# Another order for the products of a pair in the second phase of a GNN + low-rank FFN kernel

## The chip, the cores and the metric

The kernel runs on one core of one Trainium2 chip. The metric is the device time of one execution in microseconds (us). TensorE is PE in the profile (its weight loads are PEld), VectorE is DVE, ScalarE is ACT, GpSimd is POOL, and SyncE (SP) issues most DMAs.

## The reference

x is 10000 x 1024 in f32, with 5000 edges. Two residual stages follow one another:

```python
x = x + gnn(layernorm(x))      # h = xn @ W.T + b, then a normalised sum over edges and self
x = x + ffn(layernorm(x))
# ffn: base_out   = x @ base_W.T + base_b                      1024 -> 1024
#      shared_out = (x @ shared_A.T) @ shared_B.T              rank 16
#      gate       = softmax(x @ router_W.T + router_b)         6 experts, top 2 kept, renormalised
#      routed_out = sum_e gate_e * (x @ routed_A[e].T) @ routed_B[e].T   rank 16 each
```

## The kernel before, in words

**Phases.** The rows are cut into 79 tiles of 128. The first phase makes `h` for all tiles and stores it. The second phase, which starts in its steady form about 1005 us into the span, takes a first tile alone and then 39 pairs of tiles (`PAIRS2`). `pipeline` (line 150) writes pairs 0 to 3 and the last three out as straight code and runs pairs 4 to 35 in a hardware loop whose body holds four pairs (`DEEP`). Every engine has its own program with the same loop.

**Numbers.** A 1024 x 1024 product of a pair of tiles is done in seven products of half-size blocks, as in Strassen-Winograd, instead of eight. The left operands of the blocks are A11, A12, A21, A22 and the sums S1 to S4; the right operands are B11, B21, B22 and T1 to T4. Every operand is split into a high and a low f32r part, so a product (`product2`, line 1484) is 12 matmuls: for each of four k, hi x hi, hi x lo and lo x hi, each 128x512.

**Banks.** `first_bank` (two), `second_bank` (one), `third_bank` (two) and `narrow_bank` (one) are PSUM banks of 512 f32. S1 x T1 opens `third_bank`, and S4 x B22 is later added on top of it. A11 x B11 opens `first_bank`; ACT copies it to `second_bank` (`begin_second2`), where S2 x T2, S3 x T3 and A22 x T4 are added one after the other. Between these additions DVE reads the bank into the row sums `acc` (`weighed_sum`, line 2118, one STT; `added_bank`, line 2126, one TT). Each reading raises `f_ok`, and PE waits for the right count before it adds the next product: S3 x T3 waits for F_C12A, S4 x B22 for F_C22 (before the change), A22 x T4 for F_C22A (before the change).

**Low rank.** `narrow` (line 1496) multiplies the pair by the 118 narrow columns (rank rows and router logits) in 24 matmuls. ACT copies the result out (`narrow_out`), PE turns it to rows (`narrow_to_rows`, line 1510), DVE picks the experts (`choose`, lines 2066 to 2090, 16 small operations) and scales the hidden values (`hidden`), PE turns these back to columns (`hidden_to_columns`, line 1519), ACT makes their high part (`hidden_high`) and DVE their low part (`hidden_low`, line 2106). Then `low` (line 1526) adds three matmuls per result block to the banks.

**Order on PE for a pair, before.** S1 x T1; narrow_to_rows; S2 x T2; transpose_a of the next pair; A12 x B21; hidden_to_columns; S3 x T3; wait for the hidden parts; low twice; A11 x B11 of the next pair; transpose_b of the next pair; A22 x T4; low; S4 x B22; low; narrow of the next pair.

**Order on DVE for a pair, before.** y_low of S4; choose; weighed_sum of the second bank (F_C12A); hidden; statistics of a coming tile; y_low of A11; the tile's scale and shift (lines 2047, 2049, after a power on POOL); hidden_low; weighed_sum of the second bank (F_C22A); added_bank of the third bank (F_C22); weighed_sum of the first bank (F_C11); the next pair's four sums; weighed_sum of the second bank (F_C21); y_low of S1, A21, A12, A22; statistics, y_low of S2, scale, y_low of S3; at the start of the next step the added_bank of the third bank (F_C12).

**Order on ACT for a pair.** narrow_out; normalise one tile (line 1235); high part of S4; exponent; y11 and its high part; a copy of A12; normalise the other tile, which waits for the shift of line 2049; hidden_high; then the next pair's A21 copy and high parts, and the copy of A11 x B11 into the second bank. All waits are in program order on each engine; `y_done` counts the products in PE's order, and `y_product_at` (line 466) gives a product's count.

Of the kernel before, what the change touches and what calls it, by code (L numbers as in the profile page):

```python
# [41 lines left out]
PAIRS2 = (TILES - 1) // 2  # L42
# [13 lines left out]
A11, S1, S2, A12, S3, A22, S4, A21 = range(8)  # L56
B11, T1, T2, B21, T3, T4, B22 = range(7)
# [11 lines left out]
F_C12A, F_C22A, F_C22, F_C11, F_C21, F_C12 = range(1, 7)  # L69
# [92 lines left out]
def gnn_ffn(nc, x, src, dst, w_t, b, base_t, b_low, router_b, out, deg_dram, spill_dram):  # L162
# [5 lines left out]
    with ExitStack() as ctx:  # L168
# [297 lines left out]
        def y_product_at(p, n):  # L466

            if n == A11:
                return 5 if isinstance(p, int) and p == 0 else 7 * p + 3
            more = n > S3 and not (isinstance(p, int) and p + 1 == PAIRS2)  # L470
            return 7 * p + 5 + n + more

        def y_at(p, n):

# [2 lines left out]
        def f_at(p, v):  # L477

            return 6 * p + 2 + v
# [851 lines left out]
        def _(pe):  # L1331
# [148 lines left out]
            def ready(p, n):  # L1480
                pe.wait_ge(y_hi_ok, y_at(p, n))
                pe.wait_ge(y_lo_ok, y_at(p, n))
# [13 lines left out]
            def narrow(nt):  # L1496

                ps = narrow_bank[0:HCOLS, 0:nt * P]
                for k in range(KB):
                    hi, lo = (row_hi, row_lo) if k < 4 else (right_hi, right_lo)  # L1500
                    m_hi, m_lo = hi[:, 0:nt, k % 4, :], lo[:, 0:nt, k % 4, :]
                    nc.tensor.matmul(ps, narrow_hi[:, k, :], m_hi, start=(k == 0), stop=False,
                                     skip_group_check=True)
                    nc.tensor.matmul(ps, narrow_lo[:, k, :], m_hi, start=False, stop=False,
                                     skip_group_check=True)
                    last = nc.tensor.matmul(ps, narrow_hi[:, k, :], m_lo, start=False,
                                            stop=(k == KB - 1), skip_group_check=True)
                last.then_inc(narrow_done, 1)

            def narrow_to_rows(p, nt):  # L1510
                pe.wait_ge(narrow_t_ok, p + 2)
                for t in range(nt):
                    at = 2 * P + t * HCOLS
                    last = nc.tensor.transpose(narrow_bank[:, at:at + HCOLS],
                                               narrow_t[:, t * P:(t + 1) * P],
                                               ident[0:HCOLS, 0:HCOLS])
                last.then_inc(narrow_back, 1)

            def hidden_to_columns(p, nt):
                pe.wait_ge(hs_ok, p + 2)  # L1520
                for t in range(nt):
                    last = nc.tensor.transpose(narrow_bank[0:KLOW, t * P:(t + 1) * P],
                                               hs[:, t, :], ident[:])
                last.then_inc(hst_done, 1)
# [29 lines left out]
            def hidden_ready(p):  # L1554
                pe.wait_ge(hs_hi_ok, p + 2)
                pe.wait_ge(hs_lo_ok, p + 2)
# [29 lines left out]
            split("low")  # L1586
            low(first_bank[1][:], 0, 0)
            low(third_bank[1][:], 0, 1)
            ready(0, A22)
            narrow(2)  # L1590

            def step(s):
                p, q = s.pair(0), s.mod(0, 2)
                ready(p, S1)
                if s.has(-2):
                    pe.wait_ge(f_ok, f_at(s.pair(-2), F_C12))
                elif s.has(-1):
                    pe.wait_ge(f_ok, 2)
                product2(third_bank[q][:], S1, T1, True)
                narrow_to_rows(p, 2)  # L1600
                ready(p, S2)
                pe.wait_ge(y_begun, p + 2)
                if not s.has(-1):
                    split(T2)
                product2(second_bank[:], S2, T2, False)
                if s.has(1):
                    transpose_a(s.pair(1), ((y21_ok, p + 1), (y_lo_ok, y_at(p, A22))))
                product2(first_bank[q][:], A12, B21, False)
                hidden_to_columns(p, 2)
                ready(p, S3)  # L1610
                pe.wait_ge(f_ok, f_at(p, F_C12A))
                if not s.has(-1):
                    split(T3)
                product2(second_bank[:], S3, T3, False)
                hidden_ready(p)
                if not s.has(-1):
                    split("step")
                low(second_bank[:], 1, 1)
                low(first_bank[q][:], 0, 0)
                if s.has(1):  # L1620
                    ready(s.pair(1), A11)
                    if s.has(-1):
                        pe.wait_ge(f_ok, f_at(s.pair(-1), F_C11))
                    else:
                        pe.wait_ge(f_ok, 1)
                    product2(first_bank[1 - q][:], A11, B11, True)
                    transpose_b(s.pair(1))
                pe.wait_ge(f_ok, f_at(p, F_C22A))
                if not s.has(-1):
                    split(T4)  # L1630
                product2(second_bank[:], A22, T4, False)
                low(second_bank[:], 1, 2)
                ready(p, S4)
                pe.wait_ge(f_ok, f_at(p, F_C22))
                product2(third_bank[q][:], S4, B22, False)
                low(third_bank[q][:], 0, 1)
                if s.has(1):
                    ready(s.pair(1), A22)
                    narrow(2)

            pipeline(pe, step, PAIRS2 - 1)

# [1 line left out]
        def _(dve):  # L1644
# [489 lines left out]
            def sums2(p, last):  # L2134

                dve.wait_ge(y21_ok, p + 1)
                dve.wait_ge(zb_done, 2 * p + 2)
                nc.vector.tensor_tensor(y_raw[S1], bt[1][:], y_raw[A21], ALU.add) \
                    .then_inc(y_sum_ok, 1)
                dve.wait_ge(y_sum_ok, 4 * p + 1)  # L2140
                nc.vector.tensor_tensor(y_raw[S2], y_raw[S1], y11[:], ALU.subtract) \
                    .then_inc(y_sum_ok, 1)
                nc.vector.tensor_tensor(y_raw[S3], y11[:], y_raw[A21], ALU.subtract) \
                    .then_inc(y_sum_ok, 1)
                dve.wait_ge(y_sum_ok, 4 * p + 2)
                dve.wait_ge(y12_ok, p + 1)
                if last is not None:
                    dve.wait_ge(y_lo_ok, y_at(last, S4))
                nc.vector.tensor_tensor(ys4[:], y_raw[A12], y_raw[S2], ALU.subtract) \
                    .then_inc(y_sum_ok, 1)  # L2150
                dve.wait_ge(y_sum_ok, 4 * p + 4)

            def lows(p):
                y_low(p, S1, y_raw[S1])
                y_low(p, A21, y_raw[A21])
                y_low(p, A12, y_raw[A12])
                y_low(p, A22, bt[1][:])
# [27 lines left out]
            def step(s):  # L2185
                p, q = s.pair(0), s.mod(0, 2)
                if s.has(-1):
                    b = Pair(s.k, s.q - 1)
                    added_bank(b, 0, 1, third_bank[1 - q][:], F_C12A, (low_done, 4 * p + 2))
                if not s.has(0):  # L2190
                    return
                y_low(p, S4, ys4[:])
                choose(p, 2)
                weighed_sum(s.acc(0, 0), s.tile(0, 0), 1, second_bank[:],
                            (y_done, y_product_at(p, S2)))
                hidden(p, 2)
                if s.has(1):
                    pair_statistics(s, 1, 1)
                    y_low(s.pair(1), A11, y11[:])
                    acc_scales(s.tile(1, 1))  # L2200
                hidden_low(p, 2)
                weighed_sum(s.acc(0, 1), s.tile(0, 1), 1, second_bank[:], (low_done, 4 * p + 3))
                added_bank(s, 1, 1, third_bank[q][:], F_C22A, (y_done, y_product_at(p, S1)))
                weighed_sum(s.acc(0, 0), s.tile(0, 0), 0, first_bank[q][:], (low_done, 4 * p + 4))
                if s.has(1):
                    sums2(s.pair(1), p)
                weighed_sum(s.acc(0, 1), s.tile(0, 1), 0, second_bank[:], (low_done, 4 * p + 5))
                if s.has(1):
                    lows(s.pair(1))
                    if s.has(2):  # L2210
                        pair_statistics(s, 2, 0)
                    y_low(s.pair(1), S2, y_raw[S2])
                    if s.has(2):
                        acc_scales(s.tile(2, 0))
                    y_low(s.pair(1), S3, y_raw[S3])
# [39 lines left out]
```

## Time and profile before

| | |
|---|---|
| Median of 3 runs | 2184.48 us (2183.88 to 2186.34) |
| Profiled execution | 2182.27 us |
| Its span | 2180.5 us |
| Mean granted TensorE clock | 0.968 of full |
| PE busy | 1986.5 us (91%) |
| DVE busy | 1473.3 us (68%) |
| ACT busy | 900.9 us (41%) |
| POOL busy | 917.8 us (42%) |

The span is the time from the first to the last instruction of the profiled execution; the other 1.8 us lie around it. A busy PE is not PE at full speed: its granted clock can halve, and its matmuls then take nearly twice as long while they still count as busy. An engine is idle before an instruction for the time in square brackets, and the name behind `<-` is what ended that wait. Consecutive matmuls overlap in the records, so the distance between starts tells the pace.

### The profile page before, as it was taken

The numbers are of one execution on the slowest core, as the hardware profiler recorded it, in microseconds if no ns is written. First come the engines' busy times: TensorE is split into PE (matmuls) and PEld (weight loads), VectorE is DVE, ScalarE is ACT, GpSimd is POOL, SyncE is SP. The second block draws the span as 40 slices with busy tenths as digits, with TensorE's granted clock in tenths as the row PEclk, the third lists the DMA queues.
The fourth block names the chain that finished last, engine by engine and source line by source line (L and its number), as shares of the span: only waits on it lengthen the run. The fifth ranks groups of instructions, "written<-read, shape, count | busy, mean of one in ns | idle before, by whom it ended". The sixth has DMA issues, their size and how long they took to land.

```text
span 2180.5 us, 31608 instructions
## 1 busy us (share of the span) xinstructions
PE 1986.5 (91%) x9583; PEld 1627.0 (75%) x9583; DVE 1473.3 (68%) x3525; ACT 900.9 (41%) x1533; POOL 917.8 (42%) x954
## 2 busy tenths in 40 slices
PE   7999999999999999638999999999989999899999
PEld 6777777777778788426777787777777777777777
DVE  6878888787776666536666665666656666566665
ACT  4455555555555555423333333333333333333332
POOL 1703444444335200154555445454445444544540
PEclk9999999999999999868999999999999999999999
DMA  6524445454444443742333332333223323333321
GB/s 252 187 102 166 171 172 179 157 193 150 172 126 165 124 166 126 249 106 59 86 96 88 91 93 73 87 90 97 76 77 89 96 76 85 84 93 83 80 65 49
DMA packets 148959, 260.20 MB, mean 119 GB/s; under 512 B 56077, under 2 KB 75357, under 8 KB 148822
## 3 DMA queue, kind: packets, MB, share of 16 engines
q1 hardware_dynamic: 99478, 237.85, 30.4%
q0 software_dynamic: 49344, 20.85, 7.6%
q8 instruction: 46, 0.75, 0.2%
q14 instruction: 91, 0.75, 0.1%
HBM read 273.80 MB, written 129.74 MB: 185 GB/s over the span
## 4 chain that ended last, share of the span: by engine, by line
issue 51%; POOL 27%; PE 10%; DVE 5%; ACT 3%; DMA 2%; POOLq 1%; DVEq 0%; SPq 0%; ACTq 0%
POOL acc L828 14%; POOL piece L797 2%; POOL counted L764 2%; POOL pw L899 2%; POOL counts L778 2%; POOL xpw L706 2%; POOL tick_pool L681 2%; POOL slots L785 1%; DVE xn L1817 1%; PE bo L1488 1%; PE bo L1337 1%; PE bo L1490 1%; PE bo L1492 1%; PE bo L1339 1%; PE bo L1341 1%
## 5 line engine op out<-in xcount | busy, mean ns | idle before, releaser
L828 POOL DMA_INDIRECT acc<-h_rows,row_now x312 | 494.1, 1584 | 111.5 <-issue 111.2
L1348 PE MATMUL bo<-wr_hi,left_hi 128*128 128x512 f32 x1008 | 403.7, 401 | 17.5 <-issue 10.5
L1352 PE MATMUL bo<-wr_hi,left_lo 128*128 128x512 f32 x1008 | 394.9, 392 | 0.0
L1350 PE MATMUL bo<-wr_lo,left_hi 128*128 128x512 f32 x1008 | 394.6, 391 | 0.0
L706 POOL TENSOR_TENSOR xpw<-xpin,neg_half 128x1 f32<-128x1 f32 x79 | 72.7, 921 | 506.1 <-DVE xpin L1659 506.1
L1488 PE MATMUL bo<-wr_hi,sum_hi 128*128 128x512 f32 x624 | 252.0, 404 | 0.0
L1492 PE MATMUL bo<-wr_hi,sum_lo 128*128 128x512 f32 x624 | 246.0, 394 | 0.0
L1490 PE MATMUL bo<-wr_lo,sum_hi 128*128 128x512 f32 x624 | 245.8, 394 | 0.0
L1348 PEld LDWEIGHTS bo<-wr_hi,left_hi 128*128 128x128 f32 x1008 | 190.5, 189 | 67.7 <-issue 31.2
L899 POOL TENSOR_TENSOR pw<-pin,neg_half 128x1 f32<-128x1 f32 x79 | 75.0, 949 | 370.2 <-DVE pin L2034 370.0
L1352 PEld LDWEIGHTS bo<-wr_hi,left_lo 128*128 128x128 f32 x1008 | 190.2, 189 | 40.5
L1350 PEld LDWEIGHTS bo<-wr_lo,left_hi 128*128 128x128 f32 x1008 | 190.8, 189 | 36.6
L981 ACT ACTIVATE un<-xn,xshift,xscale 128x1024 f32<-128x1024 f32 x79 | 98.3, 1244 | 269.4 <-issue 269.4
L1235 ACT ACTIVATE z_half<-acc,shift,scale 128x512 f32<-128x512 f32 x158 | 119.6, 805 | 126.4 <-DVE shift L2049 126.4
L2123 DVE SCALAR_TENSOR_TENSOR acc<-acc,dis,bo 128x512 f32<-128x512 f32 x158 | 117.7, 745 | 63.3 <-PE bo L1532 62.2
L1492 PEld LDWEIGHTS bo<-wr_hi,sum_lo 128*128 128x128 f32 x624 | 118.0, 189 | 25.9
L1490 PEld LDWEIGHTS bo<-wr_lo,sum_hi 128*128 128x128 f32 x624 | 118.3, 190 | 21.8
L1488 PEld LDWEIGHTS bo<-wr_hi,sum_hi 128*128 128x128 f32 x624 | 118.0, 189 | 21.9
L1528 PE MATMUL bo<-bl_hi,hs_hi 113*128 113x512 f32 x158 | 70.3, 445 | 69.3 <-DVE hs_lo L2106 68.2
L1488 PE MATMUL bo<-wr_hi,right_hi 128*128 128x512 f32 x320 | 131.8, 412 | 0.1
L1278 ACT ACTIVATE row_raw<-bt 128x512 f32<-128x512 f32 x39 | 23.3, 598 | 255.3 <-PE bt L1538 255.3
L1492 PE MATMUL bo<-wr_hi,right_lo 128*128 128x512 f32 x320 | 125.0, 391 | 0.0
(229 smaller groups left out, 4373.5 us busy)
## 6 DMA issues: line engine op xcount, KB each, us to landing
xn<-x SPq DMA_DIRECT2D x79, 512.0 KB, 4.4
r_rows<-xn SPq DMA_DIRECT2D x79, 512.0 KB, 2.7
acc<-r_rows SPq DMA_DIRECT2D x79, 512.0 KB, 4.3
out<-acc SPq DMA_DIRECT2D x79, 512.0 KB, 3.1
h_rows<-hrow SPq DMA_DIRECT2D x144, 256.0 KB, 2.2
acc<-h_rows,row_now POOLq DMA_INDIRECT x312, 3.8
wr_raw<-w_t SPq DMA_DIRECT2D x16, 256.0 KB, 6.2
piece<-base_t SPq DMA_DIRECT2D x64, 64.0 KB, 4.2
```

The source lines that it names most:

```text
L706: nc.gpsimd.tensor_tensor(xpw[t % 2][:], xpin[t % 2][:], neg_half[:, 0:1], ALU.pow) \
L828: nc.gpsimd.indirect_dma_start(to[:], None, h_dram, bass.IndirectOffsetOnAxis(ap=at, axis=0), bounds_check=NPAD - 1, oob_is_err=False, com ...
L899: nc.gpsimd.tensor_tensor(pw[:], pin[:], neg_half[:, 0:1], ALU.pow) \
L981: nc.scalar.activation(un[:], xn[t % 6][:], ACT.Identity, bias=xshift[t % 2][:], scale=xscale[t % 2][:]) \
L1235: ins = nc.scalar.activation(z_half[v][:], acc[a][:, half(v)], ACT.Identity, bias=shift[:], scale=scale[:])
L1348: nc.tensor.matmul(ps, left_hi[n][:, k, :], wr_hi[n][:, k, :], start=False, stop=False, skip_group_check=True)
L1350: nc.tensor.matmul(ps, left_hi[n][:, k, :], wr_lo[n][:, k, :], start=False, stop=False, skip_group_check=True)
L1352: last = nc.tensor.matmul(ps, left_lo[n][:, k, :], wr_hi[n][:, k, :], start=False, stop=(k == 3), skip_group_check=True)
L1488: nc.tensor.matmul(ps, y_hi[n][:, k, :], wr_hi[w][:, k, :], start=(begins and k == 0), stop=False, skip_group_check=True)
L1490: nc.tensor.matmul(ps, y_hi[n][:, k, :], wr_lo[w][:, k, :], start=False, stop=False, skip_group_check=True)
L1492: last = nc.tensor.matmul(ps, y_lo[n][:, k, :], wr_hi[w][:, k, :], start=False, stop=(k == 3), skip_group_check=True)
L2123: nc.vector.scalar_tensor_tensor(av, av, dis[:, bass.ds(t, 1)], bank, ALU.mult, ALU.add).then_inc(f_ok, 1)
```

## The change

It touches only the second phase, and no instruction is added or dropped.

- PE: `narrow` of a pair moves from the end of the step before to behind S1 x T1; S2 x T2 comes ahead of narrow_to_rows instead of behind it; hidden_to_columns moves from ahead of S3 x T3 to behind it; S4 x B22 moves from behind A22 x T4 to ahead of the wait for the hidden parts.
- DVE: the third bank (S1 x T1) is now read by the weighed_sum that raises F_C22A, placed ahead of hidden_low, and S4 x B22 waits for it. The second bank after the low-rank rows is added behind it (F_C22), and A22 x T4 waits for that. y_low of S1 goes inside the next pair's sums, and the y_lows of A21, A12 and A22 go ahead of the weighed_sum of F_C21.
- `y_product_at` follows the new order of products.

```diff
@@ y_product_at
             if n == A11:
-                return 5 if isinstance(p, int) and p == 0 else 7 * p + 3
-            more = n > S3 and not (isinstance(p, int) and p + 1 == PAIRS2)
-            return 7 * p + 5 + n + more
+                return 5 if isinstance(p, int) and p == 0 else 7 * p + 4
+            if n == S4:
+                return 7 * p + 10
+            last = isinstance(p, int) and p + 1 == PAIRS2
+            return 7 * p + 12 - last if n == A22 else 7 * p + 5 + n
@@ PE
             low(third_bank[1][:], 0, 1)
-            ready(0, A22)
-            narrow(2)
 ...
                 product2(third_bank[q][:], S1, T1, True)
-                narrow_to_rows(p, 2)
+                ready(p, A22)
+                narrow(2)
                 ready(p, S2)
                 pe.wait_ge(y_begun, p + 2)
                 if not s.has(-1):
                     split(T2)
                 product2(second_bank[:], S2, T2, False)
+                narrow_to_rows(p, 2)
                 if s.has(1):
                     transpose_a(s.pair(1), ((y21_ok, p + 1), (y_lo_ok, y_at(p, A22))))
                 product2(first_bank[q][:], A12, B21, False)
-                hidden_to_columns(p, 2)
                 ready(p, S3)
                 pe.wait_ge(f_ok, f_at(p, F_C12A))
                 if not s.has(-1):
                     split(T3)
                 product2(second_bank[:], S3, T3, False)
+                hidden_to_columns(p, 2)
+                ready(p, S4)
+                pe.wait_ge(f_ok, f_at(p, F_C22A))
+                product2(third_bank[q][:], S4, B22, False)
                 hidden_ready(p)
 ...
-                pe.wait_ge(f_ok, f_at(p, F_C22A))
+                pe.wait_ge(f_ok, f_at(p, F_C22))
                 if not s.has(-1):
                     split(T4)
                 product2(second_bank[:], A22, T4, False)
                 low(second_bank[:], 1, 2)
-                ready(p, S4)
-                pe.wait_ge(f_ok, f_at(p, F_C22))
-                product2(third_bank[q][:], S4, B22, False)
                 low(third_bank[q][:], 0, 1)
-                if s.has(1):
-                    ready(s.pair(1), A22)
-                    narrow(2)
@@ DVE, sums2 and lows
                 nc.vector.tensor_tensor(y_raw[S2], y_raw[S1], y11[:], ALU.subtract) \
                     .then_inc(y_sum_ok, 1)
+                y_low(p, S1, y_raw[S1])
 ...
             def lows(p):
-                y_low(p, S1, y_raw[S1])
@@ DVE, step
                     acc_scales(s.tile(1, 1))
+                weighed_sum(s.acc(0, 1), s.tile(0, 1), 1, third_bank[q][:],
+                            (y_done, y_product_at(p, S1)))
                 hidden_low(p, 2)
-                weighed_sum(s.acc(0, 1), s.tile(0, 1), 1, second_bank[:], (low_done, 4 * p + 3))
-                added_bank(s, 1, 1, third_bank[q][:], F_C22A, (y_done, y_product_at(p, S1)))
+                added_bank(s, 1, 1, second_bank[:], F_C22A, (low_done, 4 * p + 3))
                 weighed_sum(s.acc(0, 0), s.tile(0, 0), 0, first_bank[q][:], (low_done, 4 * p + 4))
                 if s.has(1):
                     sums2(s.pair(1), p)
+                    lows(s.pair(1))
                 weighed_sum(s.acc(0, 1), s.tile(0, 1), 0, second_bank[:], (low_done, 4 * p + 5))
                 if s.has(1):
-                    lows(s.pair(1))
```

## Rows read from the trace of the kernel before

**Rows 1.** PE's waits from 1005 to 2160 us (total us, times, longest).

```profile
PE bo L1528 <- DVE hs_lo L2106: 68.2, 37, 2.9
PE bo L1522 <- DVE hs L2098: 13.0, 7, 2.2
```

**Rows 2.** Busy time per stretch; 38 stretches, each from one narrow_to_rows to the next.

```profile
core 0: us, PE busy (x) PEld busy (x) DVE busy (x) ACT busy (x) POOL busy (x), PEclk, DMA share, GB/s
1034.23:1062.85 28.62, 27.50 (x142) 22.73 (x140) 19.44 (x52) 10.42 (x19) 15.17 (x16) 1.00 0.34 92
...
1483.44:1517.07 33.63, 29.37 (x141) 23.86 (x140) 20.37 (x53) 10.35 (x19) 15.47 (x16) 0.95 0.30 80
1517.07:1547.85 30.78, 29.00 (x142) 23.89 (x140) 19.54 (x52) 10.42 (x19) 15.34 (x16) 0.94 0.32 86
...
1856.63:1888.67 32.04, 27.71 (x142) 22.73 (x141) 20.28 (x53) 10.35 (x19) 15.84 (x16) 1.00 0.29 81
...
sum 1153.38, PE 1071.12 PEld 883.26 DVE 738.82 ACT 394.12 POOL 560.55; mean PE 28.19 PEld 23.24 DVE 19.44 ACT 10.37 POOL 14.75
```

**Rows 3.** PE in order of time, one step: start, duration, line, tiles, idle before.

```profile
1517.07 0.37 PE L1514 MATMUL bo<-ident,narrow_t 118*128 118x118 f32 x2
1517.20 0.48 PE L1488 MATMUL bo<-wr_hi,sum_hi 128*128 128x512 f32 x1
...
1520.06 1.04 PE L1538 MATMUL bt<-ident,z_half 128*128 128x128 f32 x8
1520.85 0.48 PE L1488 MATMUL bo<-wr_hi,right_hi 128*128 128x512 f32 x1
...
1523.68 0.38 PE L1522 MATMUL bo<-ident,hs 128*113 128x128 f32 x2
...
1528.60 0.47 PE L1528 MATMUL bo<-bl_hi,hs_hi 113*128 113x512 f32 x1 [1.78 <-DVE hs_lo L2106]
```

**Rows 4.** DVE in order of time, the same step.

```profile
1517.54 0.16 DVE L2066 TENSOR_TENSOR lg<-bo,rb_rows 128x12 f32<-128x12 f32 x1
...
1521.56 0.75 DVE L2123 SCALAR_TENSOR_TENSOR acc<-acc,dis,bo 128x512 f32<-128x512 f32 x1
...
1525.94 0.16 DVE L2049 SCALAR_TENSOR_TENSOR shift<-mv,scale 128x1 f32<-128x1 f32 x1
...
1528.03 0.42 DVE L2106 TENSOR_TENSOR hs_lo<-bo,hs_hi 113x256 fp32r<-113x256 f32 x1 [1.93 <-ACT hs_hi L1258]
```

**Rows 5.** PE ahead of that step: transpose_b, first of narrow, first of S1.

```profile
1503.57 1.04 PE L1538 MATMUL bt<-ident,z_half 128*128 128x128 f32 x8
...
1511.39 0.35 PE L1502 MATMUL bo<-row_hi,narrow_hi 128*118 128x256 f32 x1
...
1514.30 0.39 PE L1488 MATMUL bo<-wr_hi,sum_hi 128*128 128x512 f32 x1
```

**Rows 6.** DVE in the same stretch: low parts of S1, A22 and S2.

```profile
1508.76 0.68 DVE L2114 TENSOR_TENSOR sum_lo<-sum_raw,sum_hi 128x512 fp32r<-128x512 f32 x1
...
1510.56 0.68 DVE L2114 TENSOR_TENSOR right_lo<-bt,right_hi 128x512 fp32r<-128x512 f32 x1
...
1513.09 0.68 DVE L2114 TENSOR_TENSOR sum_lo<-sum_raw,sum_hi 128x512 fp32r<-128x512 f32 x1
```

**Rows 7.** DVE at one return of the loop, ahead of that pair's choose.

```profile
1484.10 0.69 DVE L2132 TENSOR_TENSOR acc<-acc,bo 128x512 f32<-128x512 f32 x1 [2.39 <-issue]
...
1486.22 0.69 DVE L2114 TENSOR_TENSOR sum_lo<-ys,sum_hi 128x512 fp32r<-128x512 f32 x1 [1.43 <-issue]
```

**Rows 8.** Three more of PE's waits, in order of time.

```profile
1491.83 0.47 PE L1522 MATMUL bo<-ident,hs 128*113 128x128 f32 x2 [1.63 <-DVE hs L2098]
...
1559.43 0.47 PE L1528 MATMUL bo<-bl_hi,hs_hi 113*128 113x512 f32 x1 [1.85 <-DVE hs_lo L2106]
...
1932.14 0.77 PE L1528 MATMUL bo<-bl_hi,hs_hi 113*128 113x512 f32 x1 [2.89 <-DVE hs_lo L2106]
```

**Rows 9.** PE's wait ahead of the first pair's narrow.

```profile
997.22 0.54 PE L1502 MATMUL bo<-row_hi,narrow_hi 128*118 128x256 f32 x1 [5.22 <-DVE right_lo L2114]
```

## The prediction, made before the changed kernel was run

> **What bounds the kernel now.** I read the waits of PE first, then the busy time per step, then one step of PE and of DVE side by side. The change touches only the second phase, so only what lies behind 1005 us counts. There PE is the bound: each of the 38 steps between two narrow_to_rows has 27.4 to 27.5 us of PE work at the full clock (27.50 in the first row) and takes 28.6 us or more [rows 2]. What is left is one wait of PE per step for the low part of the hidden values, 68.2 us over 37 times, and a second one at the returns of the loop, 13.0 us over 7 times [rows 1]. The third loss is the clock: 17 of the 38 stretches show a PEclk of 0.94 or 0.95 and their PE busy time is 29.0 instead of 27.45, so a fall from 2.4 to 1.2 GHz costs 1.55 us [rows 2].
>
> The side-by-side rows say what the wait hangs on. Take the start of narrow_to_rows, 1517.07, as zero. DVE begins choose at +0.47, weighed_sum of S2 x T2 at +4.49, the scale chain ends with the shift at +8.87; ACT normalises behind it (1.5 us of work), makes the high hidden part, and DVE's low part runs from +10.96 [rows 4]. PE reaches the same point with its work at about +9.45 and starts low at +11.53 [rows 3]. So the wait is set by a serial DVE chain that begins at narrow_to_rows and has nothing to do with hidden_to_columns, which stands at +6.61.
>
> **The change part by part.** No instruction is added; the cost is in where PE meets that chain.
>
> Up to narrow_to_rows nothing moves in time. Before, from transpose_b to the end of narrow was A22 x T4, low, S4 x B22, low, narrow: 1503.57 to 1514.30, 10.73 us, then S1 x T1 2.77 [rows 5, 3]. After, S1 x T1 takes the place of S4 x B22, and S2 x T2 that of S1 x T1: the same lengths. Are its operands there? With transpose_b at the same time, y_low of S1 comes right behind S2's sum and ends by about 1507.4, against a need at 1508.6; the two sums behind it and A21, A12, A22 end by about 1510.4, against 1511.4; S2's low part ends at 1513.77 as before (the order of DVE behind it does not change), against 1514.3 [rows 6, 5]. The copy into the second bank needs F_C21, now behind the lows, about 1511.1 + 0.7: in time by 2.5 us. All hidden; the smallest cover is 0.5 us for S2. Narrow's own wait of 0.07 us (A22's low part ended at 1511.24, narrow began at 1511.39) goes.
>
> S3 x T3 meets a new wait. It still needs the weighed_sum of S2 x T2, which is behind choose: start +4.49, 0.75 long, and about 0.15 until PE starts (low part ended 1528.45, PE at 1528.60 [rows 4, 3]): +5.4. PE now has only transpose_a (0.79) and A12 x B21 (2.83) in between [rows 3] and is there at +3.75. It waits 1.6 us. Where the tile work starts choose a little earlier this is 1.2.
>
> S4 x B22 meets a second one, and this is the one that counts. It needs F_C22A, and the weighed_sum that raises it stands on DVE behind hidden, statistics, y_low of A11 and the scale chain, because the edit puts it there: shift starts at +8.87, the sum starts 0.13 later, 0.75 long, 0.15 to PE: S4 x B22 at +9.9. S3 x T3 and hidden_to_columns are through at +8.35, so PE waits 1.55 us again. Its 2.86 us then end at +12.76. The hidden parts are ready at +11.4 as before, so low waits for nothing, but starts at +12.75 instead of +11.53. Queued behind the waiting S4 x B22 are low, the next A11 x B11 and transpose_b, from which the next pair's sums and its choose come, so the delay is carried round. Less 0.07 for narrow's wait and a little at the restart of low (0.31 to its second matmul instead of 0.23): **1.15 us more per step**. Both ends: 1.0, if the semaphores pass in 0.05 us as in the loop-edge wait, and 1.3. Over 38 steps 43.7 us (38 to 49). In the other steps both times hang on the same shift, so the difference stays.
>
> The wait at the loop's return: DVE stops 2.39 and 1.43 us for issue [rows 7] and choose begins 3.39 instead of 0.47 behind narrow_to_rows (1486.83 against 1483.44). The whole chain is 2.9 later before and after; PE waits 4.4 us ahead of S3 x T3 instead of 1.63 and 2.63 in two places. No change beyond the 1.15.
>
> The clock. What do shorter waits bring? After 1005 us the timeline of PE has 15 waits up to 1.63 us (1.04 to 1.63, the longest is the first of rows 8), and none is followed by a fall. Of 30 waits of 1.69 and over, 17 are. Two of the 17 came at the loop's return ahead of the second wait of the step, which swallowed them: 32.04 is a return without a fall, 33.63 one that pays for it [rows 2]. So falls cost 15 x 1.55 = 23.3 us now. In the changed kernel, by the sums above and the profile's way of measuring (0.15 less), most steps have waits of 1.1 to 1.5 us, under that line, and 2.8 us of products between them. What stays: every fourth step S4's wait is only 0.2 shorter than low's wait before, which was 1.85 to 2.89 there [rows 8]; eight such steps, six in ten with a fall, 7.4 us. And eight returns of the loop with 4.4 us of idle: a fall there lands on S3 x T3, ahead of S4's wait, which swallows most of it; I put 0.4 each, 3.2 us.
>
> Here a rule speaks against the gain. The rows show falls only behind waits of 1.69 us and over [rows 8, 2]. The Trainium skill (TensorE: Matmul & The Clock Gate, "A second HAM failure mode: psum-queue depth-cycling") says that frequent micro-idles between groups of matmuls are enough to make the clock oscillate, and the change makes two such idles of one. By the rows the sum has 10.6 us of falls left; by that rule it would have one fall a step (the second rival below).
>
> Prologue and end. Before, PE waits 5.22 us for A22's low part ahead of the first narrow, and that narrow runs at half clock (0.54 for its first matmul against 0.35) [rows 9, 5]. After, S1 x T1 fills most of that wait, since its low part is ready 3.6 us earlier; I get narrow at 997.1 at full clock, ready to end at 1000.0, S2 x T2 to 1003.2, and narrow_to_rows at 1003.3 instead of 1005.65: -2.4 (if the clock still falls there, between -2.4 and +2.8). In the last pair S2 x T2 is ahead of zero (-2.86), S3 waits 1.9 since no transposes are there, and A22 x T4 0.1 more for its bank: -0.8.
>
> **Sum.** 43.7 - 23.3 + 7.4 + 3.2 - 2.4 - 0.8 = +27.8 us on the profiled execution's 2182.27 (span 2180.5 and 1.8 around it): 2210.1. The median of the runs shown is 2.2 above that execution, so I forecast 2212 us.
>
> **The rivals.**
> 1. *The products hide it as the order suggests* (other side). If F_C22A were raised before PE has done S3 x T3, S4 x B22 would not wait; low would start at +11.5 as before, and the falls would go: 2184.5 - 23.3 + 3.2 (returns) - 3.2 = 2161. It decides at the point where the shift starts earlier than +7.3; the shift starts at +8.87 here, and in no step before 8.1 by the timeline, and the sum is behind it in program order. 7%.
> 2. *The clock falls in every step.* Two waits per step, S4's on the path: 37 x 1.55 = 57.4 instead of 10.6, so 2259. For: the two waits are close together, and a fall in S4's part delays everything. Against: 15 short waits without one. 10%.
> 3. *Little happens.* The per-step loss is 0.6 or less and equals the falls that go: 2212 - 38 x 0.6 = 2189 and, with no fall left at all, 2184. For it the two semaphores and DVE's restart would both have to be faster than any row. 5%.
> 4. The forecast: 78%. Its own bounds: no falls left at all 2201.5; per-step 1.0, 2206; 1.3 and falls in two of three steps, about 2236. Added together at their ends about 2195 to 2240.
>
> **How the numbers follow.** A change under 0.2% (4.4 us) can't be told from none. Faster: rival 1, 7%. Same: rival 3 mostly, 5%. Slower: the forecast, rival 2 and the rest, 88%. The range for 8 in 10 is 2194 to 2240: it leaves rivals 1 and 2 and half of rival 3 out.
>
> **What would show it right or wrong.** In the changed profile, PE's waits should name S3 x T3 (weighed_sum of L2123, 1.1 to 1.5 us) and S4 x B22 (the same line, 1.1 to 1.5, more in every fourth step), and no wait of low for the hidden low part. A stretch between narrow_to_rows without a fall should be 29.7 to 30.4 us instead of 28.6 to 29.3, and a loop return 33.2 instead of 32.04. Stretches with PEclk under 1.00 should drop from 17 to about a dozen, mostly at returns. DVE's wait for the hidden high part should be shorter, since weighed_sum fills it. The forecast is wrong if S4 x B22 starts without a wait, if a wait of under 1.6 us is followed by a fall, or if S2 x T2 or S1 x T1 waits for a low part (then it is slower still).

## The result, and the profile after

The changed kernel takes **2202.8 us** (median of 4 runs, 2199.6 to 2203.5) against 2185.4 for the kernel before (2183.9 to 2187.3, 4 runs on the same chip). The ratio is 1.0076, with a 95% interval of 1.0059 to 1.0094. So it is slower by 0.8%, in the forecast's direction, 9 us below its 2212 and inside its range. The profiled execution took 2203.0 us, its span 2201.2; the mean granted clock rose from 0.968 to 0.972. Two words are used below: a *fall* is a stretch of time at the lower level of the granted clock, which shows as a PEclk under 1.00, and a *return* is the step in which the hardware loop goes back to its first pair; there are seven.

The engines' line of the page:

```profile
PE 1980.1 (90%) x9583; PEld 1625.4 (74%) x9583; DVE 1476.4 (67%) x3525; ACT 903.3 (41%) x1533; POOL 921.6 (42%) x954
```

PE's waits from 1000 us to the end (total us, times, longest):

```profile
PE bo L1490 <- DVE acc L2122: 107.0, 68, 4.6
PE bo L1490 <- issue: 1.2, 1, 1.2
```

The wait of each step for the hidden low part [rows 1] is gone. In its place PE waits 68 times for a weighed_sum (L2122), always ahead of a product (L1490). The same step as in [rows 3] looks like this on PE (L1516 is narrow_to_rows, L1540 transpose_a, L1524 hidden_to_columns, L1530 low):

```profile
1525.81 0.37 PE L1516 MATMUL bo<-ident,narrow_t 118*128 118x118 f32 x2
1526.01 1.04 PE L1540 MATMUL bt<-ident,z_half 128*128 128x128 f32 x8
1526.81 0.48 PE L1490 MATMUL bo<-wr_hi,right_hi 128*128 128x512 f32 x1
...
1531.14 0.50 PE L1490 MATMUL bo<-wr_hi,sum_hi 128*128 128x512 f32 x1 [1.32 <-DVE acc L2122]
...
1534.02 0.38 PE L1524 MATMUL bo<-ident,hs 128*113 128x128 f32 x2
...
1535.63 0.50 PE L1490 MATMUL bo<-wr_hi,sum_hi 128*128 128x512 f32 x1 [1.23 <-DVE acc L2122]
...
1538.48 0.39 PE L1530 MATMUL bo<-bl_hi,hs_hi 113*128 113x512 f32 x1
```

And on DVE, as in [rows 4] (first of choose, sum of S2 x T2, shift, sum of S1 x T1, hidden low part):

```profile
1526.31 0.16 DVE L2065 TENSOR_TENSOR lg<-bo,rb_rows 128x12 f32<-128x12 f32 x1
...
1530.34 0.75 DVE L2122 SCALAR_TENSOR_TENSOR acc<-acc,dis,bo 128x512 f32<-128x512 f32 x1
...
1534.72 0.16 DVE L2048 SCALAR_TENSOR_TENSOR shift<-mv,scale 128x1 f32<-128x1 f32 x1
1534.83 0.75 DVE L2122 SCALAR_TENSOR_TENSOR acc<-acc,dis,bo 128x512 f32<-128x512 f32 x1
...
1536.81 0.42 DVE L2105 TENSOR_TENSOR hs_lo<-bo,hs_hi 113x256 fp32r<-113x256 f32 x1 [1.24 <-ACT hs_hi L1260]
```

With narrow_to_rows as zero: choose +0.50, sum of S2 x T2 +4.53, S3 x T3 +5.33, shift +8.91, sum of S1 x T1 +9.02, S4 x B22 +9.82, low +12.67. DVE's chain is where it was; low comes 1.14 us later. The hidden low part is ready at +11.4 and nobody waits for it.

Some of the 38 stretches between narrow_to_rows, and their sum, as in [rows 2] (length, busy times, PEclk third from the end):

```profile
1034.08:1063.63 29.55, 27.51 (x141) 22.93 (x140) 19.44 (x52) 10.41 (x19) 15.19 (x16) 1.00 0.34 90
...
1432.48:1462.74 30.26, 27.63 (x141) 22.92 (x140) 19.54 (x52) 10.49 (x19) 15.26 (x16) 1.00 0.32 86
...
1492.67:1525.81 33.14, 29.01 (x142) 24.06 (x140) 20.48 (x53) 10.37 (x19) 15.45 (x16) 0.95 0.30 80
1525.81:1555.99 30.18, 27.63 (x142) 22.93 (x140) 19.59 (x52) 10.55 (x19) 15.17 (x16) 1.00 0.33 88
...
1931.54:1966.06 34.52, 30.30 (x141) 24.93 (x140) 19.52 (x52) 10.48 (x19) 15.64 (x16) 0.90 0.30 78
...
sum 1175.46, PE 1067.30 PEld 885.46 DVE 742.75 ACT 396.67 POOL 561.66; mean PE 28.09 PEld 23.30 DVE 19.55 ACT 10.44 POOL 14.78
```

Nine stretches show a PEclk under 1.00 instead of 17: the seven returns of the loop and two ordinary steps. Four of the returns and one of the two steps show 0.90 instead of 0.95: about twice as much time at the lower level. A straight step went from 28.62 to 29.55 us; ordinary steps of the loop without a fall took 28.9 to 29.3 us before and take 29.9 to 30.6 now.

The spans differ by 20.7 us. The 38 stretches make +22.1 (1175.46 against 1153.38); the first of them begins at 1004.36 instead of 1005.65, -1.3; what follows the last is 0.1 shorter.

### The profile page after: what moved, and what is told of

It reads as the page before. It is cut to its first block, busy times and chain, and to the rows that moved or that the text cites. A ratio compares the mean times of both kernels' runs of the same rounds, so it can differ in the third digit from the quotient of the medians.

```text
span 2201.2 us, 31600 instructions
## 1 busy us (share of the span) xinstructions
PE 1980.1 (90%) x9583; PEld 1625.4 (74%) x9583; DVE 1476.4 (67%) x3525; ACT 903.3 (41%) x1533; POOL 921.6 (42%) x954
## 4 chain that ended last, share of the span: by engine, by line
issue 54%; POOL 28%; PE 6%; DVE 6%; ACT 2%; DMA 2%; POOLq 1%; DVEq 0%; SPq 0%; ACTq 0%
POOL acc L830 15%; POOL piece L799 2%; POOL counted L766 2%; POOL pw L901 2%; POOL counts L780 2%; POOL tick_pool L683 2%; POOL xpw L708 2%; POOL slots L787 1%; DVE xn L1816 1%; PE bo L1339 1%; PE bo L1341 1%; PE bo L1343 1%; DMA r_rows<-xn 1%; DVE xst L1654 1%; DVE left_lo L1830 1%
## 5 line engine op out<-in xcount | busy, mean ns | idle before, releaser
L1490 PE MATMUL bo<-wr_hi,sum_hi 128*128 128x512 f32 x624 | 260.8, 418 | 111.5 <-DVE acc L2122 108.8
L1492 PE MATMUL bo<-wr_lo,sum_hi 128*128 128x512 f32 x624 | 251.8, 403 | 0.0
L1494 PE MATMUL bo<-wr_hi,sum_lo 128*128 128x512 f32 x624 | 251.2, 403 | 0.0
L1490 PEld LDWEIGHTS bo<-wr_hi,sum_hi 128*128 128x128 f32 x624 | 121.5, 195 | 157.5 <-DVE acc L2122 114.0
L1280 ACT ACTIVATE row_raw<-bt 128x512 f32<-128x512 f32 x39 | 23.3, 598 | 277.5 <-PE bt L1540 277.5
L1490 PE MATMUL bo<-wr_hi,right_hi 128*128 128x512 f32 x320 | 132.3, 413 | 0.1
L2131 DVE TENSOR_TENSOR acc<-acc,bo 128x512 f32<-128x512 f32 x78 | 53.2, 682 | 108.6 <-PE bo L1534 91.9
L1492 PE MATMUL bo<-wr_lo,right_hi 128*128 128x512 f32 x320 | 124.9, 390 | 0.0
```

Of the source, the lines that this page charges most:

```text
L1490: nc.tensor.matmul(ps, y_hi[n][:, k, :], wr_hi[w][:, k, :], start=(begins and k == 0), stop=False, skip_group_check=True)
L1492: nc.tensor.matmul(ps, y_hi[n][:, k, :], wr_lo[w][:, k, :], start=False, stop=False, skip_group_check=True)
L1494: last = nc.tensor.matmul(ps, y_lo[n][:, k, :], wr_hi[w][:, k, :], start=False, stop=(k == 3), skip_group_check=True)
L2131: nc.vector.tensor_tensor(av, av, bank, ALU.add).then_inc(f_ok, 1)
```

## The experiments

Each changed run was timed beside the kernel before on the same chip; the ratios are to that kernel. The theory that they test: the cost is the place of the weighed_sum of S1 x T1 on DVE, behind the scale chain, which S4 x B22 waits for; PE's order as such is nearly indifferent.

### 1. The sum of S1 x T1 at the start of the step

```diff
-F_C12A, F_C22A, F_C22, F_C11, F_C21, F_C12 = range(1, 7)
+F_C22A, F_C12A, F_C22, F_C11, F_C21, F_C12 = range(1, 7)
@@ DVE, step
+                weighed_sum(s.acc(0, 1), s.tile(0, 1), 1, third_bank[q][:],
+                            (y_done, y_product_at(p, S1)))
                 y_low(p, S4, ys4[:])
                 choose(p, 2)
 ...
-                weighed_sum(s.acc(0, 1), s.tile(0, 1), 1, third_bank[q][:],
-                            (y_done, y_product_at(p, S1)))
                 hidden_low(p, 2)
```

> The changed kernel with one edit: DVE's weighed_sum of the third bank (S1 x T1, F_C22A) goes from behind the scale chain to the start of the step, ahead of y_low of S4. Theory (S4 x B22 waits because of that sum's place on DVE, and the delay is carried round): the wait of S4 x B22 goes, low starts 11.6 us behind narrow_to_rows instead of 12.67, limited by the hidden low part again; a step without a fall takes 29.1 instead of 30.2, S3 x T3's wait of 1.3 stays, falls only at the returns of the loop. 2169 us (2158 to 2178), faster than both. Rival A (the moved narrow and the moved S2 x T2 cost the time by themselves): the step stays at 29.9 or more, 2195 to 2203. Rival B (the clock is what counts, two waits a step): more falls than in the changed kernel, 2185 or above.

Measured: 2172.2 us (2167.8 to 2173.3), ratio 0.9907 (0.9876 to 0.9938). PE's waits behind 1000 us:

```profile
PE bo L1490 <- DVE acc L2122: 69.9, 38, 5.4
PE bo L1530 <- DVE hs_lo L2105: 11.8, 26, 1.9
```

The stretches between narrow_to_rows, one step and the sum:

```profile
1542.56:1571.38 28.82, 27.63 (x141) 22.78 (x140) 19.46 (x52) 10.48 (x19) 15.34 (x16) 1.00 0.32 90
...
sum 1143.94, PE 1062.91 PEld 878.87 DVE 741.25 ACT 396.93 POOL 561.50; mean PE 27.97 PEld 23.13 DVE 19.51 ACT 10.45 POOL 14.78
```

The waits per step halve: 38 of the 68 stay, those ahead of S3 x T3, and low waits for the hidden low part again, mostly under a microsecond. Most ordinary steps take 28.8 to 29.5 us, two of them 29.8 and 30.4. One sum, moved on DVE into a gap in which DVE had waited 0.9 us for ACT anyway, turns the slower kernel into one faster than the kernel before. Rival A (the moved narrow and S2 x T2 cost the time by themselves, 2195 us or more) and rival B (more falls than before the edit; there are seven, all at returns) are out.

### 2. hidden_high ahead of the normalising, in the changed kernel

```diff
@@ ACT, step
                     first_row_right2(s.pair(1), y_product_at(p, A12))
-                    norm(s.tile(1, 1), s.acc(1, 1), (za_done, 2 * p + 6))
                 hidden_high(p, 2)
+                if s.has(1):
+                    norm(s.tile(1, 1), s.acc(1, 1), (za_done, 2 * p + 6))
```

> The changed kernel with one edit on ACT: hidden_high ahead of the normalising of the other tile. The hidden parts are ready 0.5 to 1.7 us earlier. Theory (in the changed kernel low waits for nothing and the hidden chain is off the path): no change, 2199 to 2206. Rival (the hidden chain still bounds low): steps shorten by up to 1.1 us, 2160 to 2175.

Measured: 2205.5 us (2203.2 to 2208.3), ratio 1.0072 (1.0043 to 1.0101), as the changed kernel itself. ACT now makes the high part ahead of its normalising (1537.53 and 1538.09 in one step), and nothing gets faster: the hidden chain is off the path there. The same edit is worth 100 us where it is on the path (experiment 4).

### 3. S4 x B22 back behind A22 x T4

```diff
                 product2(second_bank[:], S3, T3, False)
                 hidden_to_columns(p, 2)
-                ready(p, S4)
-                pe.wait_ge(f_ok, f_at(p, F_C22A))
-                product2(third_bank[q][:], S4, B22, False)
                 hidden_ready(p)
 ...
                 low(second_bank[:], 1, 2)
+                ready(p, S4)
+                product2(third_bank[q][:], S4, B22, False)
                 low(third_bank[q][:], 0, 1)
```

with the products' counts of the kernel before.

> The changed kernel with S4 x B22 put back behind A22 x T4; narrow behind S1 x T1, S2 x T2 ahead of narrow_to_rows and hidden_to_columns behind S3 x T3 stay. Theory (between narrow_to_rows and low PE has only transposes, A12 x B21 and S3 x T3 left against a chain of 11.5 us): low still starts at 11.5, the work behind it is 2.86 us longer, so a step without a fall takes 31.8, and the wait ahead of low is 3.0 us, so that most steps have a fall of 1.5: 2300 us (2262 without falls, 2320 with one in each step). So the move of S2 x T2 is worth minus 2.8 us a step and that of S4 x B22 plus 1.7. Rival A': the order of S2 and narrow is harmless, and S4 ahead is what costs: about 2185, as the kernel before.

Measured: 2278.6 us (2273.5 to 2281.6), ratio 1.0398 (1.0363 to 1.0433). PE's waits behind 1000 us:

```profile
PE bo L1528 <- DVE hs_lo L2102: 114.1, 38, 3.4
PE bo L1488 <- DVE acc L2119: 46.4, 38, 2.0
```

Two of the stretches, one with a fall, one without, and the sum:

```profile
1561.21:1594.74 33.53, 29.14 (x142) 24.07 (x140) 19.66 (x52) 10.51 (x19) 15.44 (x15) 0.95 0.29 78
...
1628.20:1659.78 31.58, 27.61 (x142) 22.93 (x140) 19.49 (x51) 10.44 (x19) 15.47 (x15) 1.00 0.27 68
...
sum 1249.07, PE 1087.68 PEld 900.37 DVE 744.31 ACT 395.68 POOL 564.65; mean PE 28.62 PEld 23.69 DVE 19.59 ACT 10.41 POOL 14.86
```

The wait ahead of low is 3.0 us, the step 31.6 without a fall and 33.5 with one. The two halves of the change work against each other, as expected: with all of it but the move of S4 x B22 a step without a fall loses 2.4 (29.2 to 31.6), and with S4 x B22 ahead of low it gets 1.4 back (30.2). That the 2.4 come from S2 x T2, which no longer fills the time between narrow_to_rows and low, is argued; the other moves were not taken back one by one. The median is 22 us under the 2300 expected. The number of falls isn't the reason: 24 stretches have one, and 2300 lies where about 25 would, by the expectation's own 2262 and 2320. The returns are: its 2262 adds some 2.6 us to every stretch, but the two returns without a fall took 31.99 and 32.28 us, no more than the 32.04 and 32.10 of the kernel before.

### 4. The ACT edit alone, on the kernel before

The diff is that of experiment 2.

> The kernel BEFORE with one edit on ACT: hidden_high ahead of the normalising of the other tile (line 1321 behind line 1322). Theory (the wait ahead of low was set by the chain choose, statistics, shift, normalise 1.5 us, hidden high, hidden low, and not by PE's order): the high part is ready 0.7 us behind hidden_to_columns, the low part right behind the shift, low starts at 9.65 instead of 11.53 behind narrow_to_rows; a step takes 27.5 instead of 29.2 (or 30.7 with a fall), a return of the loop about 30.2; waits too short for falls. 2095 us (2085 to 2120). Rival (the hidden values are late because hidden_to_columns is late): less than 10 us gained. Rival (DVE's own round from transposes to choose becomes the bound): step 28.3, 2125.

Measured: 2089.9 us (2088.6 to 2092.9), ratio **0.9541** (0.9512 to 0.9570). Once more, on another chip:

> The kernel before with the ACT edit alone once more, on the same chip as the two others: 2089.9 us was measured; 2086 to 2093 expected, so 4 to 8 us above the changed kernel with three edits.

2091.8 us (2088.6 to 2094.4), ratio 0.9565 (0.9541 to 0.9590). The timeline of ACT in one step of the kernel before, then the same of this one (the first run):

```profile
1523.88 0.60 ACT L1273 ACTIVATE right_raw<-bt 128x512 f32<-128x512 f32 x1 [1.93 <-PE bo L1492]
1526.21 1.52 ACT L1235 ACTIVATE z_half<-acc,shift,scale 128x512 f32<-128x512 f32 x2 [1.74 <-DVE shift L2049]
1527.64 0.36 ACT L1258 ACTIVATE hs_hi<-bo 113x256 fp32r<-113x256 f32 x1
```

```profile
1513.19 0.60 ACT L1273 ACTIVATE right_raw<-bt 128x512 f32<-128x512 f32 x1 [1.92 <-PE bo L1493]
1513.68 0.38 ACT L1258 ACTIVATE hs_hi<-bo 113x256 fp32r<-113x256 f32 x1
1515.60 1.52 ACT L1235 ACTIVATE z_half<-acc,shift,scale 128x512 f32<-128x512 f32 x2 [1.54 <-DVE shift L2050]
```

That step as a stretch:

```profile
1506.39:1533.63 27.24, 27.24 (x141) 22.75 (x140) 19.35 (x52) 10.43 (x19) 15.45 (x16) 1.00 0.36 96
```

ACT had sat idle for 1.74 us waiting for the shift while the hidden columns lay ready in PSUM, and then put 1.5 us of normalising ahead of a 0.36 us copy for which PE stood still. With the copy first, PE is busy for the whole 27.24 us of this step, and one stretch of 38 has a fall instead of 17. The wait that the change tried to cover with products could be taken away.

### 5. Both sums first

On top of experiment 1, the sum of S2 x T2 ahead of choose:

```diff
                 y_low(p, S4, ys4[:])
+                weighed_sum(s.acc(0, 0), s.tile(0, 0), 1, second_bank[:],
+                            (y_done, y_product_at(p, S2)))
                 choose(p, 2)
-                weighed_sum(s.acc(0, 0), s.tile(0, 0), 1, second_bank[:],
-                            (y_done, y_product_at(p, S2)))
```

> The changed kernel with two edits on DVE: the weighed_sum of the third bank at the start of the step, as in the first experiment, and the weighed_sum of S2 x T2 ahead of choose instead of behind it. No product of PE waits for a sum any more, and the chain to the hidden low part is 0.3 us shorter; all of PE's idle time of a step is one wait ahead of low, 1.6 to 1.9 us. Theory with the clock as the rows show it (waits of 1.3 and 0.4 a step have no falls, waits of 1.7 to 1.9 have them about every other time): steps without a fall 28.6 to 28.8 instead of 28.8 to 29.15, but some 12 of them with a fall: 2172 us (2160 to 2182), no better than with the one edit. Rival (the number of waits, not their length, brings the falls): one wait has fewer falls, 2155.

Measured: 2172.3 us (2168.3 to 2184.0, 10 runs), ratio 0.9930 (0.9903 to 0.9957). The forecast of no gain holds, though not quite by its own sum. Two stretches:

```profile
1516.61:1547.34 30.73, 28.87 (x142) 24.01 (x141) 19.47 (x52) 10.54 (x19) 15.14 (x16) 0.94 0.32 86
1547.34:1576.15 28.81, 27.26 (x142) 22.86 (x140) 19.50 (x52) 10.48 (x19) 15.30 (x16) 1.00 0.33 90
```

Each of the 31 ordinary steps has one wait, of 1.1 to 2.6 us, and four of them a fall, where experiment 1 has none outside the returns. I had expected a dozen; but 18 of the 31 waits were 1.63 us or less, and none of these was followed by a fall, while four of the 13 of 1.78 us and more were. So the rival's reading (number of waits, not length) isn't needed, though with waits that near to each other this run does not tell the two apart sharply. Two others do: experiment 3, with 24 falls at waits of 3.0 us, and experiment 8, whose ordinary steps have three waits of 0.9 to 1.6 us each and no fall at all.

### 6. All three edits on the changed kernel

> The changed kernel with both weighed_sums moved as above and hidden_high ahead of the normalising on ACT. Theory (PE's order is nearly indifferent once nothing on DVE or ACT stands in its way): a step takes PE's own work, 27.2 us, a return of the loop 30.2, as in the kernel before with the ACT edit alone: 2088 us (2080 to 2100). Rival (the changed order is better where the chains are short, since S4 x B22 covers the hidden parts at the returns too): 2075. Rival (the changed order costs something of its own): 2105 or more.

Measured: **2083.7 us** (2082.9 to 2084.7), ratio 0.9523 (0.9491 to 0.9554). Again, beside the run of experiment 4:

> The changed kernel with its three edits once more, on the same chip as the two others: 2083.7 us was measured; 2080 to 2088 expected.

2083.2 us (2080.7 to 2088.2), ratio 0.9528 (0.9503 to 0.9554). A return of the loop and an ordinary step, in the first run:

```profile
1446.59:1477.21 30.62, 27.91 (x141) 22.77 (x140) 20.90 (x54) 10.49 (x19) 15.57 (x16) 1.00 0.33 87
...
1504.26:1531.32 27.06, 27.06 (x142) 22.94 (x141) 19.44 (x52) 10.60 (x19) 15.91 (x16) 1.00 0.36 96
```

In all but three of the 31 ordinary steps PE is busy from end to end (in those three it waits 0.1 to 0.4 us), no stretch shows a fall, and this is the fastest version found: 0.4% below the kernel before with the ACT edit (2083.2 and 2091.8 on one chip), 5.4% below the change as made (2202.8, in runs of their own). Its returns cost 3.6 to 4.1 us above an ordinary step, where experiment 4's cost about 3.0: the rival's reason, S4 x B22 as cover at the returns, is not borne out. Of the 5.4 us between the two profiled spans of the first chip 3.1 lie in the 38 stretches, by ordinary steps of 27.05 instead of some 27.2 us, and 2.2 behind them. What is left at a return begins with DVE's stops for issue [rows 7]; that they cause all of it isn't shown.

### 7. The wait of S3 x T3 by itself

The sum of S1 x T1 first and hidden_high first, the sum of S2 x T2 behind choose as it was.

> The changed kernel with the weighed_sum of the third bank at the start of the step and hidden_high ahead of the normalising on ACT; the weighed_sum of S2 x T2 stays behind choose. Theory: S3 x T3 still waits 1.0 to 1.3 us for it and nothing else waits, so a step takes 28.45 to 28.7 us, without falls outside the returns: 2155 us (2148 to 2165). So the wait that the new order puts ahead of S3 x T3 is worth 1.3 us a step by itself. Rival (that wait is only slack): as the run with all three edits, 2090.

Measured: 2150.8 us (2147.7 to 2151.2), ratio 0.9825 (0.9792 to 0.9858). One stretch:

```profile
1564.57:1592.90 28.33, 27.34 (x142) 22.87 (x140) 18.03 (x49) 10.59 (x19) 15.18 (x16) 1.00 0.35 92
```

28.33 against 27.06 in experiment 6: the wait ahead of S3 x T3 is worth 1.27 us a step. At the returns it is worth more: 33.8 to 35.4 us, all with a fall, against 30.6 to 31.2 without one. In the changed kernel itself it should cost nothing in an ordinary step, since S4 x B22 waits behind it until +9.8 anyway, and the forecast counted only the second wait; this sum was not moved alone there.

### 8. The low parts back in their old order

The changed kernel with the low part of S1 behind the four sums and all of them behind the weighed_sum of F_C21.

> The changed kernel with the low parts back where they were on DVE: y_low of S1 behind the four sums, and all of them behind the weighed_sum of F_C21. Theory (the cover that I counted on): S1 x T1 needs its low part at 5.0 us behind transpose_b and gets it at 5.9, so it waits 0.9, and narrow, S2 x T2 and narrow_to_rows all come 0.9 later: 2237 us (2225 to 2245). Rival (there is slack on the way to choose): 2203.

Measured: 2233.4 us (2231.8 to 2235.3), ratio 1.0209 (1.0176 to 1.0243). PE's waits behind 1000 us:

```profile
PE bo L1490 <- DVE acc L2122: 98.8, 70, 3.5
PE bo L1490 <- DVE sum_lo L2113: 29.8, 32, 1.0
PE bo L1490 <- ACT sum_hi L1244: 5.1, 6, 0.9
```

A wait of 0.9 ahead of S1 x T1 appears (29.8 and 5.1 us over 38 times) and the run is some 31 us slower than the changed kernel was in its own runs. Ordinary steps of the loop take 31.0 to 31.6 us instead of 29.9 to 30.6. So this small part of the change was needed and did its work, and there is no slack between S1 x T1 and choose.

### 9. Two edits on the kernel before

hidden_high first, and the sum of S2 x T2 ahead of choose, with PE's order untouched.

> The kernel BEFORE (PE's order untouched) with two edits: hidden_high ahead of the normalising on ACT, and DVE's weighed_sum of S2 x T2 ahead of choose. Theory (once the chains are short PE's order matters only at the returns of the loop, where S2 x T2 behind narrow_to_rows covers more of DVE's late choose): ordinary steps at PE's own 27.1 us as with all three edits on the changed kernel, returns 29.9 instead of 30.6 to 31.2: 2075 us (2070 to 2084), 3 to 10 us below the changed kernel with three edits. Rival (the changed order is the better base): above it by 2 us or more.

Measured: 2167.6 us (2164.2 to 2169.4), ratio 0.9906 (0.9883 to 0.9928). This expectation missed by 93 us. Here PE's order does matter: S2 x T2 stands behind narrow_to_rows, so a sum ahead of choose holds choose back until that product is through. DVE in one step, in which narrow_to_rows starts at 1545.41:

```profile
1548.59 0.75 DVE L2124 SCALAR_TENSOR_TENSOR acc<-acc,dis,bo 128x512 f32<-128x512 f32 x1 [2.61 <-PE bo L1493]
1549.25 0.16 DVE L2067 TENSOR_TENSOR lg<-bo,rb_rows 128x12 f32<-128x12 f32 x1
```

And PE further on in it:

```profile
1553.61 0.47 PE L1523 MATMUL bo<-ident,hs 128*113 128x128 f32 x2 [1.43 <-DVE hs L2099]
```

Choose starts at +3.84 instead of +0.47, and hidden_to_columns waits (39 waits, 57.5 us). I had carried the edit over by its text and not by what is done when; the move of S2 x T2 is what makes room for it. The theory's second half, that PE's order is nearly indifferent, therefore does not hold in general: it held only between experiments 4 and 6, and experiments 3 and 9 are against it. One thing comes for free here: the returns take 29.8 to 30.2 us (one, with a fall, 30.9), hardly more than the ordinary steps of 29.6 to 30.2, though DVE stops for issue as long as ever (17.3 and 10.4 us over seven returns). In the ordinary step shown DVE waits 2.61 us for PE ahead of the sum; at the return that was looked at, the stops stand in place of that wait.

## Why the prediction was right

- **The mechanism** held at each of its steps. Both new waits stand where they were put, at +5.33 and +9.82 against the +5.4 and +9.9 of the sum; at each return there is one wait ahead of S3 x T3, of 4.1 to 4.6 us against the 4.4 put there; choose, the shift and the hidden parts did not move; low waits for nothing. Experiments 1 and 2 show that S4 x B22's sum is the cause: moved, the step drops by 1.0 to 1.4 us; the hidden chain, shortened, changes nothing.
- **"1.15 us more per step"** was 0.94, the mean over the 19 stretches that have a fall in neither kernel (29.55 against 28.62 and 30.26 against 29.33 are two of them, 0.93 each). Low is 1.14 later, where the sum had 1.22, since PE took up S4 x B22 0.05 us behind the end of the sum and not 0.15. Behind that 0.2 is won, where I had counted 0.07 and a little: in the step of 30.26 us 0.09 between low and transpose_b and 0.12 between transpose_b and the next narrow_to_rows. Over 38 steps that makes 35.7 instead of 43.7, so this term was 8.0 too large, more than the whole 7.1 us between the sum of +27.8 and the measured +20.7. The third rival (0.6 or less a step) is out.
- **The falls.** The reading of the waits' lengths (no fall behind any up to 1.63) held: in the changed kernel's 38 stretches no wait up to 1.93 us was followed by a fall. What the new falls and the longer returns add is 22.1 - 35.7 + 23.3 = 9.7 us against 10.6 forecast, but in another mix, so that this agreement is partly luck: four of the seven returns had a fall of about twice the time at the lower level, which the sum had not priced, and paid up to 1.7 more than the others (34.80 against 33.14) instead of 0.4; and only two ordinary steps have a fall instead of five, behind waits of 2.43 and 3.23 us.
- **The second rival**, a fall in every step from two short waits, got no support. The rule of the Trainium skill beside it (TensorE: Matmul & The Clock Gate, section "A second HAM failure mode: psum-queue depth-cycling", on micro-idles between groups of matmuls) did not show here at two waits a step of 0.95 to 1.93 us, nor at the three of 0.9 to 1.6 us of experiment 8.
- **Cover.** S1's, A22's and S2's low parts were in time, and experiment 8 shows the first was needed.
- **Prologue and end.** PE waits 1.51 and 0.79 us ahead of the first S1 x T1 and narrow instead of 5.22, and narrow runs at the full clock. The first stretch begins 1.3 us earlier though the first tile's narrow_to_rows was 2.3 later in this execution (968.59 against 966.33), so the gain is 3.6 against 2.4. In the spans only 1.3 of it is left. The end brought 0.1 instead of 0.8. So the +20.7 is the sum's +27.8 less 8.0 for the step, less 0.9 for falls and returns, plus 1.1 ahead of the stretches and 0.7 behind them. The other 2 us between the forecast of 2212 and the median of 2202.8 are the 2.2 that were added because the median before lies above the profiled execution; after, the two agree.
- **A bound that does not add up.** For 1.3 a step and falls in two of three steps the prediction has "about 2236". By its own terms it is 2212 + 5.7 for the step + 39.3 - 10.6 for the falls, about 2246, beyond the upper end of its range. The result is far from it.
- **The first rival's point** (the sum must come before +7.3) is what experiment 1 made true. It gave 2172 rather than 2161: S3 x T3's wait stayed, and at the returns it is 5.0 to 5.4 us long, a fall follows each, and no later wait of 0.4 us or more is there to swallow it.

## What to carry to other kernels

A product moved into a wait covers it only if everything that the product needs is done by then: follow its operands and the release of its bank through the program order of the engine that gives them, and count that order's time from the same zero. Before covering a wait, look at the queue of each engine on its chain: here 1.5 us of work that PE did not need yet stood ahead of a 0.36 us copy, and swapping the two was worth 4.5% while moving the matmuls cost 0.8%. And the same edit can gain in one order of products and lose in another: with the ACT edit in place, the sum of S2 x T2 ahead of choose gained 67 us in the changed order (2150.8 to 2083.7, with the sum of S1 x T1 first) and cost 76 us in the order before (2091.8 to 2167.6).

## What the runs showed of the hardware

- In the ten profiles of the kernel before, the changed one and experiments 1 to 8, the timeline of PE behind 1005 us has 541 waits of 0.6 us or more. A wait counts as followed by a fall here when one begins within 5.5 us of the wait's start and no other wait lies between. None of the 391 under 1.65 us is followed by a fall of the clock, 64 of the 122 from 1.65 to 3.6 us are (the shortest with 1.78), and all 28 above 3.6. Whether one between is followed differs from step to step and from run to run; what decides it isn't shown. The kernel before has many waits of 1.8 to 1.9 us, and its times spread from 2178 to 2201 us over all runs, while those of experiment 6, with hardly a wait in ordinary steps, lie within 2 and 8 us on two chips.
- A fall costs little when a later wait of the same step is long enough. In experiment 8 one return has no fall and others have one (27.87 against 29.27 us of PE busy time), and they take about the same time:

```profile
1510.15:1543.25 33.10, 27.87 (x142) 22.84 (x140) 20.01 (x53) 10.23 (x19) 15.46 (x15) 1.00 0.33 91
...
1764.85:1798.02 33.17, 29.27 (x142) 23.99 (x141) 20.02 (x53) 10.23 (x19) 15.46 (x15) 0.95 0.34 92
```

  In the changed kernel no return is without a fall; an estimate for one is 32.04 + 0.94, about 33.0 us, and the return of 33.14 us with a fall is no longer than that.
- At the seven returns DVE stopped for issue, time in which it waited for nothing that the profile shows, in the kernel before, the changed one and experiments 1 to 9: some 2.4 us each, and in all but experiment 3 another 1.5 to 1.8 a little later. In experiments 4 and 6, where PE hardly waits otherwise, a return without a fall is 2.7 to 4.1 us longer than an ordinary step; in experiment 9, where DVE waits at that place in ordinary steps anyway, it is 0.1 longer on average (29.98 against 29.85).
